# Small weights packed into two transfers, prepared in DVE's wait for the repeated rows, with orders laid anew

**Trace summary.** The page is one execution under the profiler, slowest core; times in us unless marked ns, Lnnn a source line. Parts: engine busy times, 40 slices in busy tenths (PEclk is TensorE's granted clock), DMA queues, the critical chain, the costliest instruction groups (busy, mean ns, idle before and its releaser), DMA issues. The chain is left out here.

```text
span 1099.8 us, 8738 instructions
## 1 busy us (share of the span) xinstructions
PE 782.0 (71%) x2763; PEld 396.7 (36%) x2763; DVE 691.1 (63%) x1244; ACT 330.9 (30%) x801; POOL 177.3 (16%) x232
## 2 busy tenths in 40 slices
PE   0285854788997657889985588889984688773555
PEld 0132211355432323564332244554321346641333
DVE  4367555434997755558888662669878615488344
ACT  1000013630200466512202556203103675141243
POOL 3000101842000017211000144320000162100000
PEclk9998857998999869999997588989997799685555
DMA  9795400343473002537440005327440001000000
GB/s 342 227 296 198 142 1 0 94 152 122 161 247 93 15 0 64 160 95 244 153 167 0 14 15 188 96 85 220 132 147 0 1 1 37 24 0 15 0 1 14
DMA packets 39304, 108.95 MB, mean 99 GB/s; under 512 B 5636, under 2 KB 14924, under 8 KB 39244
## 3 DMA queue, kind: packets, MB, share of 16 engines
q1 hardware_dynamic: 25212, 90.23, 25.8%
q10 hardware_dynamic: 14032, 18.02, 4.9%
HBM read 100.37 MB, written 7.86 MB: 98 GB/s over the span
## 5 line engine op out<-in xcount | busy, mean ns | idle before, releaser
L409 PE MATMUL px<-ring,wsym 128*96 128x512 f32 (+1 forms) x592 | 278.4, 620 | 73.4 <-DVE ring L1075 70.6
L1075 DVE TENSOR_TENSOR ring<-rep,ring 128x1024 f32<-128x1024 f32 x144 | 173.7, 1225 | 47.7 <-DMA ring<-pool_dram 46.8
L1093 DVE SCALAR_TENSOR_TENSOR arena<-arena,cols 128x1024 f32<-128x1024 f32 (+1 forms) x160 | 187.9, 1175 | 3.7
L409 PEld LDWEIGHTS px<-ring,wsym 128*96 128x96 f32 (+1 forms) x592 | 96.9, 170 | 231.6 <-issue 183.5
L1417 POOL COPY arena<-arena 128x1024 f32<-128x1024 f32 (+1 forms) x8 | 15.4, 1954 | 455.1 <-PE px L427 455.1
L1447 POOL TENSOR_TENSOR arena<-arena 128x384 f32<-128x384 f32 x64 | 74.0, 1178 | 53.8 <-ACT arena L792 53.5
L427 PE MATMUL px<-arena,w_in 128*128 128x512 f32 (+1 forms) x64 | 47.8, 888 | 46.2 <-ACT arena L771 28.9
L1135 DVE TENSOR_TENSOR arena<-pa,k_tri 128x256 f32<-128x256 f32 x64 | 26.8, 420 | 75.2 <-PE pa L506 75.0
L1461 POOL COPY arena<-arena 32x128 f32<-32x128 f32 x128 | 51.2, 400 | 116.7 <-PE pa L506 111.4
L477 PE MATMUL pb<-w_dt,arena 128*128 128x384 f32 x128 | 60.1, 554 | 2.0 <-ACT arena L792 1.9
L735 ACT ACTIVATE XN<-XT,ln 128x96 f32<-128x96 f32 x128 | 48.2, 454 | 42.4 <-DVE ln L1047 33.5
(11 more groups left out here) (219 smaller groups left out, 1178.1 us busy)
## 6 DMA issues: line engine op xcount, KB each, us to landing
ring<-pool_dram SPq DMA_DIRECT2D x144, 512.0 KB, 4.9
rep<-pool_dram SPq DMA_DIRECT2D x12, 512.0 KB, 5.4
pool_dram<-pooled SPq DMA_DIRECT2D x24, 128.0 KB, 2.5
y_dram<-arena ACTq DMA_DIRECT2D x32, 96.0 KB
arena<-y_dram ACTq DMA_DIRECT2D x8, 384.0 KB, 3.6
rep<-pool_dram SPq DMA_DIRECT2D x8, 256.0 KB, 8.1
x<-x_dram SPq DMA_DIRECT2D x4, 384.0 KB, 3.9
ring<-pool_dram SPq DMA_DIRECT2D x4, 384.0 KB
```

The lines of the kernel that those rows point to most:

```text
L409: last = mm(px[0:C, cs], wsym[0:k, t * C:(t + 1) * C], slot(n)[0:k, cs], start=(t == 0), stop=(t == NPAIR - 1), skip_group_check=True)
L1075: v.tensor_tensor(slot(n, k), first, slot(n, k), mul).then_inc(ev["pair_pp"], 1)
L1093: ins = v.scalar_tensor_tensor(img(acc), src, w, img(acc), mul, add)
```

**Old kernel.**

| | before |
|---|---|
| time, median of 3 runs | 1102.24 us (1101.68 to 1108.62) |
| the profiled execution's own time | 1101.68 us |
| its span | 1099.8 us |
| PE busy | 782.0 us (71%) |
| DVE busy | 691.1 us (63%) |
| ACT busy | 330.9 us (30%) |
| POOL busy | 177.3 us (16%) |

**Computes.**

```python
x = x + conv0(gn(x))        # layer 0: 3x3 mean p, then sum over c, d of W[o,c,d] * p[c] * p[d]
x = x + mamba(gn(x))        # layer 1: in-projection, depthwise conv, scan in 4 directions, norm, conv branch
t = t + attn(ln(t)); t = t + ffn_fp8(ln(t))   # layer 2, on tokens
t = t + attn(ln(t)); t = t + ffn_fp8(ln(t))   # layer 3
```

**Modification.** The small weights and constants are laid side by side on the host in two arrays: `kept`, which stays on the chip, and `staged`, which lies in the arena (`z`'s place) until it has been prepared. Two transfers bring them, right behind the first piece of the pairs' weights and ahead of the second and third. `symmetric(0)` and `prepare()` run on DVE ahead of its wait for `rep`, the two TensorE operations that belong to them ahead of the first pair, and the zeroing of `full(12)`'s margin comes with the third piece. The load of the second image no longer waits for `setup`. The three strings of orders are others.

```diff
-SETUP = 16 * (len([n for n, _, _ in WEIGHTS if not n.startswith("pair")]) + len(CONSTS) - 1)
+SETUP = 2 * 16
...
+        kept = sb("kept", [128, N_KEPT])
+        W = {n: kept[0:p, o:o + m] for n, (p, o, m) in AT_KEPT.items()}
...
+        stage = rows(0, 2)[:, 0:N_STAGED]
+        S = {n: stage[0:p, o:o + m] for n, (p, o, m) in AT_STAGED.items()}
...
             spread(0)
-            sp.wait_ge(ev["setup"], 1)
             load(1)
...
                     yield "layer0"
+                if s == 0:
+                    pe.wait_ge(ev["setup_w"], SETUP)
+                    pe.wait_ge(ev["amax_in"], 1)
+                    pe.transpose(pa[0:1, 0:128], derived[:, D_AMAX:D_AMAX + 1], W["k_id"][:, :]).then_inc(ev["amax_tr"], 1)
+                    mm(pb[:, 0:E], S["k_ds"], S["w_ds"], start=True, stop=True).then_inc(ev["ds_row"], 1)
                 for t in range(NPAIR):
...
-                    if n == PREPARE:
-                        pe.wait_ge(ev["amax_in"], 1)
...
             bring_pairs(0)
+            act.dma_start(kept[:, :], kept_dram[:, :]).then_inc(ev["setup_w"], 16)
+            act.dma_start(stage, staged_dram[:, :]).then_inc(ev["setup_w"], 16)
             first = layer0(0)
             for _ in range(4):
                 next(first)
             for i in range(1, NPC):
                 bring_pairs(i)
-            bring_rest()
             run(first)
...
+                if s == 0:
+                    symmetric(0)
+                    prepare()
                 dve.wait_ge(ev["rep_in"], (s + 1) * 5 * 16)
                 for t in range(NPAIR):
                     n = s * NPAIR + t
-                    if s == 0 and t in PIECE:
+                    if s == 0 and t in PIECE[1:]:
                         symmetric(PIECE.index(t))
+                        if t == PIECE[NPC - 1]:
+                            v.memset(full(12)[C:128, :], 0.0).then_inc(ev["xn_zero"], 1)
...
                     v.tensor_tensor(slot(n, k), first, slot(n, k), mul).then_inc(ev["pair_pp"], 1)
-                    if s == 0 and t == PREPARE:
-                        prepare()
```

In the orders, the last row of TensorE's string shows the kind of difference:

```diff
-        "22222211111222222222222222222222222222222222222222222222222222222",
+        "11111111111222222222222222222222222222222222222222222222222222222",
```

More of the change, by code:

```diff
@@ L77, with places @@
     NCOL += _n
[L80 to L88, removed]
-]
[L90 to L93, removed]
+PAIR_WEIGHTS = ["pair_w", "pair_m", "pair_wt", "pair_mt"]
+KEPT = [
+    ("cols", 128, NCOL), ("w_in", 128, 448), ("w_xp", 128, 512), ("w_dt", 128, 4 * E), ("w_c1", 128, 2 * 384), ("w_c3", 128, 3 * C),
+    ("w_se1", C, 48), ("w_se2", 48, C), *((f"w_{n}{i}", C + 1, C + (n == "q")) for i in (2, 3) for n in "qkvm"),
+    ("w_ff2", C, C), ("w_ff3", C, C), ("r_b2_2", 128, C), ("r_b2_3", 128, C),
+    ("k_id", 128, 128), ("k_tri", 128, 256), ("k_mark", 128, 2), ("k_head", C, C),
+]
+STAGED = [("w_ds", K, E), ("k_ds", K, 128), ("w_1_2", C, HID), ("w_1_3", C, HID), ("w_2_2", 128, 3 * C), ("w_2_3", 128, 3 * C)]
+def places(parts):
+    at, n = {}, 0
+    for name, p, m in parts:
+        at[name] = (p, n, m)
+        n += m
+    return at, n
+AT_KEPT, N_KEPT = places(KEPT)
+AT_STAGED, N_STAGED = places(STAGED)
+assert N_STAGED <= 2 * L
 EVENTS = """setup_g setup_w setup_dma pair_dma0 pair_dma1 pair_dma2 pair_wt pair_wm wsym x_in out_dma setup xn_zero tc_zero tm_zero t_m pad_zero pad2_zero pad0_zero
@@ L109 @@
 OWN = {"act_a": 1, "act_b": 1, "act_c": 4, "act_d": 1, "dve_a": 8, "dve_b": 21, "dve_c": 30, "dve_d": 32, "s_own": 11 * NT}
-PREPARE = 24
 ORDERS = {
     "pe":
[L121 to L127, removed]
-        "22222211111222222222222222222222222222222222222222222222222222222",
-    "act":
[L130 to L136, removed]
-    "dve":
[L138 to L144, removed]
@@ new lines @@
+        "1000000000000003003333333330000000000000000000000000000000000000000000033000000000000000003300000000"
+        "0000333333311333333331131333333313333313333311000001011122222222222022200220202002200202202203022200"
+        "0000000003333333330202222020020000200202220000000000000000003332232232202220022000322020000000000330"
+        "0000000000033333331133131313333333133333333333101001001011122222222222222000222200002200202202203022"
+        "2000000000000033333333302022220200200002020222000000000000000000002202020022002220002200032200323000"
@@ new lines @@
+        "0000000003333333113331133111333313333333333333333331000101011022222222222222000222200002200202202200"
+        "2220000000000000000202222020020020200222000000000000000000022202022002220022000022020000000000000001"
+        "11111111111222222222222222222222222222222222222222222222222222222",
+    "act":
+        "0123000000000000300033333333333333333333333333333333333333333333333000000000000000000000000000000000"
+        "0000000000000000000011111111111000010111122202222222202200202222200002222022030022000000002000233333"
+        "3333333333333333333333333333333333333333332222020000200000020022000000000000000022222222022022022022"
+        "0000001111111111100001011112220222222222200202222200000222202203000022000000002000233333333333333333"
+        "3333333333333333333333333333322220200002000000202200000000000000020222220002202202202200022111111111"
+        "1101001010112222222202222200202222200000222202200000220000000000200022222020000200002022000000000000"
+        "000202222200220220220022002211111111111111122222222222222222222222222222222222222222222222222222",
@@ new lines @@
+    "dve":
+        "2300000000000000000000000000003333333003333300003003000000000000000300300000000011111111133133333111"
+        "3333333111113311113133133133111133133131111113101011010111100000100220202203000000220200022222002200"
+        "2222322222222333223233002232232322332300230032002332000022223000000000003003000000000111111111331333"
+        "3311313111113311113133133133111133133133111131010111101011110000010022020220300000220200002222222000"
+        "0222232222222233322323002232200200220020020000200032323000322223300030000300000001111111113313333313"
+        "1313111113311111111131313311313313313313313131331113101011100000100220202200000200202000020222222000"
+        "0222222222222222002222002002200200200200200020022220000000000000001111111111111111111111111111111111"
@@ L150, in order, with hybrid_kernel @@
     return ORDERS[engine]
-SETUP = 16 * (len([n for n, _, _ in WEIGHTS if not n.startswith("pair")]) + len(CONSTS) - 1)
-def hybrid_kernel(nc, x_dram, out_dram, pool_dram, y_dram, w, k):
+SETUP = 2 * 16
+def hybrid_kernel(nc, x_dram, out_dram, pool_dram, y_dram, w, kept_dram, staged_dram, k_grp_dram):
     with ExitStack() as ctx:
@@ L169, in hybrid_kernel @@
         ps3 = [pa, pb, pa]
[L172 to L175, removed]
+        k_grp = sb("k_grp", [C, C])
+        kept = sb("kept", [128, N_KEPT])
+        W = {n: kept[0:p, o:o + m] for n, (p, o, m) in AT_KEPT.items()}
+        b2r = {i: W[f"r_b2_{i}"] for i in (2, 3)}
         w1f = {2: sb("w1q2", [128, HID // 4]), 3: sb("w1q3", [128, HID // 4])}
@@ L301, in hybrid_kernel @@
         XNT, image_out = wide[:, 0:L], wide[0:C, 0:L]
-        W["w_ds"], KC["k_ds"] = wide[0:K, 0:E], wide[0:K, HL:HL + 128]
+        stage = rows(0, 2)[:, 0:N_STAGED]
+        S = {n: stage[0:p, o:o + m] for n, (p, o, m) in AT_STAGED.items()}
         h16 = [wide[:, m * HL:(m + 1) * HL].bitcast(F16) for m in range(3)]
@@ L333, in _ @@
             load(0)
-            sp.dma_start(KC["k_grp"][:, :], k["k_grp"][:, :]).then_inc(ev["setup_g"], 16)
+            sp.dma_start(k_grp[:, :], k_grp_dram[:, :]).then_inc(ev["setup_g"], 16)
             def pool_rows(at, *steps):
@@ L390, in group_norm @@
                 p, t = px, g_tiny[g]
-                mm(p[0:C, 0:1], KC["k_grp"][:, :], t[:, 0:1], start=True, stop=True).then_inc(ev[g + "_mean"], 1)
+                mm(p[0:C, 0:1], k_grp[:, :], t[:, 0:1], start=True, stop=True).then_inc(ev[g + "_mean"], 1)
                 yield "in"
                 pe.wait_ge(ev[g + "_sq"], s + 1)
-                mm(p[0:C, 1:2], KC["k_grp"][:, :], t[:, 2:3], start=True, stop=True).then_inc(ev[g + "_var"], 1)
+                mm(p[0:C, 1:2], k_grp[:, :], t[:, 2:3], start=True, stop=True).then_inc(ev[g + "_var"], 1)
                 yield "in"
@@ L411, in layer0 @@
                     last.then_inc(ev["pair_mm"], 1)
-                    if n == PREPARE:
-                        pe.wait_ge(ev["amax_in"], 1)
-                        pe.transpose(pa[0:1, 0:128], derived[:, D_AMAX:D_AMAX + 1], KC["k_id"][:, :]).then_inc(ev["amax_tr"], 1)
-                        mm(pb[:, 0:E], KC["k_ds"][:, :], W["w_ds"][:, :], start=True, stop=True).then_inc(ev["ds_row"], 1)
                     yield "layer0"
@@ L428, in project @@
                     last.then_inc(ev["inproj"], 1)
-                if s:
-                    pe.wait_ge(ev["xn_zero"], s)
+                pe.wait_ge(ev["xn_zero"], s + 1)
                 project(0, 128)
@@ L468, in layer1_scan @@
```

(80 more changed lines are left out.)

**Outcome.** The kernel now needs 3.1% less time.

The changed kernel takes 1067.27 us, the median of 4 runs (1061.8 to 1070.96), against 1101.96 us for the kernel before: a ratio of 0.9688, with a 95% interval of 0.965 to 0.9726. That is 34.7 us less. The profiled execution took 1068.88 us; its span is 1067.0 us, with PE busy for 762.5 us (71%), DVE 700.8 us (66%), ACT 316.1 us (30%) and POOL 175.2 us (16%).

The account below looks back on a forecast made before the run. In the first image's layer 0, running alone, DVE's wait and transfer-bound pairs set the time; preparing during the wait ends it near 109 instead of 139 us. That 28 to 30 us, nothing for orders, gave 1073 us, range 1056 to 1088.

Parts of the forecast that it names:

- DVE's idle time takes up the preparation: First image's layer 0 start: preparation (15.6 us) and first symmetric sum (2.9 us) fit into DVE's 20.97 us of idle time.
- The packed weights land in time: Start of the kernel: the condition that the packed weights have landed by about 25 us, so the preparation fits the wait.
- Layer 0 ends 28 to 30 us earlier: First image's layer 0: the last product ends near 109 us instead of 139 us, 28 to 30 us earlier.
- that of the pairs: DVE's 37 pairs in the first layer 0: five waiting pairs take 5.8 us, 32 at 1.70 us take 54 us.
- The small transfers compete with the rows and the ring: First layer 0: small transfers, issued singly until about 70 us, compete; DVE waits 5.01 us for one slot at 56.24 us.
- The new orders are worth nothing: Whole kernel: the new orders can give or take some 10 us, and nothing was added for them.
- The shift reaches the end: Later stages, shared by TensorE and DVE at 71% and 63%: the 28 to 30 us shift should reach the end.
- The way to the slower side: Packed weights delay the rows by 15 us, orders stretch later scans by 20 us: 1108 us; slower by over 1% 0.03.

**Why the prediction was right, and where two of its steps missed.**

The main cause of the 34.7 us is the first image's layer 0, which runs alone and ends 21.8 us earlier (its last residual starts at 120.47 instead of 142.3 us). The second cause is the new orders, some 12 us. With the old orders put back the changed kernel took 1079.14 us, 23.0 us less than the kernel before; with only the new orders the kernel before took 1089.84 us, 12.3 us less. The forecast of 1073 us, in a range of 1056 to 1088 us, holds 1067.27 us. Two of its steps were off, in opposite directions.

- **DVE's idle time takes up the preparation: right.** It was said that the 15.6 us of preparation fit into the 20.97 us for which DVE waited for the repeated rows. It did, but for a remainder: it ran from 22.30 to 41.55 us, 19.3 us, and the first pair started at 41.46 us, 4 us earlier than before and ahead of the 43 to 46 us forecast. With the preparation alone put back behind pair 24, the first pair could start at 40.04 us, so the preparation reached some 1.4 us past the wait; the first layer 0 ended 12.8 us later there, and the kernel took 1086.67 us.
- **The packed weights land in time: right, and it carries the rest.** The condition was that they land by about 25 us. DVE found them there at 22.30 us. With one transfer per weight, 30 instead of 2, the issue of the first 24 alone took 38.26 us, DVE stood idle for 31.39 us, and the kernel took 1101.77 us, nothing less than before the change. With the two packed transfers issued at that later place it took 1069.37 us, so it was not the place. Of the 38.26 us, 29.09 us went to seven issues, six of them weights of 97 rows; whether the number of transfers or these rows did it was not tested. The Trainium skill, "DMA: Bandwidth & Descriptors", section "Measured (HBM→SBUF, 128 partitions, SWDGE, issued from GpSimd)", gives the rule that transfers under 64 KB are dominated by descriptors and should be batched. For ScalarE's queue the traces agree only in part: from 9.6 to 30 us the DMA engines moved 174 GB/s with single transfers and 420 GB/s with packed ones, when two pieces of the pairs' weights moved as well, but of the single ones the last seven, of 1 to 128 KB, were issued in 4.10 us together.
- **Layer 0 ends 28 to 30 us earlier: wrong, 21.8 us.** The term that failed is that of the pairs: 5.8 us for five and 32 at 1.70 us, from first product to last near 64 us. It measured 75.2 us (41.46 to 116.66 us). The 1.70 us came from a fast stretch of the trace before, with no symmetric sum in it. The whole first run of 25 pairs there, from 45.48 to 94.14 us, gives 48.7 us or 1.95 us a pair, a symmetric sum among them; after the change the steady pairs between 50.46 and 87.10 us took 1.93 us each, a symmetric sum among them too. The wait ahead of the last pair, 4.79 us, was left out of the sum though it is 4.54 us in the kernel before as well. Without the preparation among them the pairs of the kernel before took some 78 us from first product to last, so the forecast let them gain some 14 us; they gained 3 us.
- **The small transfers compete with the rows and the ring: a small part.** A wait of 5.01 us for the ring, ahead of the sixth pair, was read as their doing. In the changed kernel, where they are gone by then, the same pair still waited 3.24 us. With the packed weights and the preparation put back among the pairs, the 25 pairs ahead of it took 44.8 us instead of 48.7 us.
- **The new orders are worth nothing: wrong, 12 us.** The forecast allowed some 10 us either way and added nothing for them. The two strings, compared, show that TensorE's last row of the old one still has steps of layers 2 and 3 ahead of and among the last image's convolution steps, and the new one has none. With the new orders alone, 70 matmuls leave the stretch behind the last scan, which shrinks from 145.3 to 133.7 us, while the end of the last scan's statistics moves only from 954.5 to 952.6 us. The engines thus took that work in earlier at no price that can be seen.
- **The shift reaches the end: right.** The 21.8 us at the end of the first layer 0 were still 20.7 us at the last statistics (954.5 and 933.8 us).
- **The way to the slower side did not come.** It had the packed weights delay the repeated rows by 15 us and the new orders stretch the later scans by 20 us. DVE did not wait for the rows at all, and the layers in between took as long as before: 813.3 us from the first layer 0's end to the last statistics, against 812.2 us, and 812.5 us with the old orders put back.

So the total came close because a start that gave 6 to 8 us less than forecast met orders that gave 12 us more. That the two partly cancelled was luck; the place of the gain, DVE's idle time at the start, was foreseen.

**What to carry to other kernels.**

Where one engine waits for a transfer at the start of a kernel and does preparatory work later, on the path, price both from the timeline, and ask first whether the data can be there in time: here two packed transfers could, and thirty separate ones lost all of the gain, most of it in the issue of seven. Read the issue of each transfer by itself before calling it their number. For a loop that waits for a ring, take the mean over a whole stage, first and last turn included, not the best stretch. Where several streams are woven, count what is left behind the last serial stage: work of other streams that stands there can be a direct price, here 12 us for 70 matmuls, and its place can be read from the order before any run.

**What the runs showed of the hardware.**

A two-input DVE instruction on 128x3 elements took 2.61 us in the preparation, where its neighbours took 0.16 us. It starts when a GpSimd multiplication starts, and ends with it. DVE's row of the changed kernel, and then GpSimd's:

```profile
25.49 2.61 DVE L1339 TENSOR_TENSOR derived<-derived 128x3 f32<-128x3 f32 x1
```

```profile
25.48 2.61 POOL L1424 TENSOR_TENSOR arena<-arena 128x1152 f32<-128x1152 f32 x1 [10.96 <-DMA arena<-pair_mt_dram]
32.26 2.61 POOL L1424 TENSOR_TENSOR arena<-arena 128x1152 f32<-128x1152 f32 x1 [4.17 <-DMA arena<-pair_mt_dram]
```

The second one, at 32.26 us, meets a cast of 128x288 elements to fp8, which takes 2.69 us instead of 0.31 us. The two overlaps lengthen these two instructions by about 4.8 us and are why the preparation took 19.3 instead of 15.6 us, though its last part had a margin's zeroing of 0.91 us less to do. The Trainium skill, "SBUF — State Buffer", section "SBUF: two separate sides", says that a VectorE instruction with two inputs in SBUF, or in a mode that uses two ports, and a GpSimd instruction lock a shared pair of ports for whole instructions and that the loser waits; this trace agrees for the two-input instruction, with 2.61 us on either engine.

Some small transfers block the queue that issues them: with one transfer per weight, 24 issues took 38.26 us, seven of them 29.09 us and the other seventeen 9.1 us, while the packed ones took 0.34 and 0.45 us at the same place. The slow ones are weights of 97 rows of 384 or 388 bytes and the one right behind them, and so they are in the kernel before; two weights of 128 rows of 384 bytes, further behind, took 0.45 us each. That the 97 rows are the cause fits both traces and was not tested by itself. What stands behind such a transfer waits too: the second and third piece of the pairs' weights were issued from 50.44 us on instead of 9.87 us.
